# Order of work in the first feed-forward stage: SiLU and gated products at the head of each round

**Profile.** How to read it: one execution, slowest core, us unless ns; L and a number is a source line. 1 busy time by engine, 2 the same in 40 slices (tenths; PEclk the granted TensorE clock), 3 DMA queues, 4 the chain that set the end, 5 groups by cost and what they waited for, 6 DMA issues and landing times. The chain is left out here.

```text
span 1953.9 us, 31959 instructions
## 1 busy us (share of the span) xinstructions
PE 1519.8 (78%) x10754; PEld 1121.8 (57%) x10754; DVE 1280.9 (66%) x5217; ACT 1053.7 (54%) x2516; POOL 671.5 (34%) x786
## 2 busy tenths in 40 slices
PE   4656999999999999969333970599999999732496
PEld 3543676767667677648223970456666666422495
DVE  4453777677777767755651546688888888674253
ACT  3324777676676767622111420489888988611232
POOL 2232555554554545520373661000000000046465
PEclk8886999999999999989656995599999999955798
DMA  4700000000000000000112542000000000011352
GB/s 148 168 1 1 1 1 2 1 1 1 2 1 1 2 1 1 2 13 1 57 34 69 119 56 52 1 2 2 1 2 1 1 2 1 23 43 34 86 119 30
DMA packets 75649, 52.88 MB, mean 27 GB/s; under 512 B 6424, under 2 KB 69658, under 8 KB 75488
## 3 DMA queue, kind: packets, MB, share of 16 engines
q1 hardware_dynamic: 59184, 40.03, 7.4%
q0 software_dynamic: 15616, 10.23, 3.8%
q10 hardware_dynamic: 688, 0.59, 0.1%
HBM read 28.25 MB, written 26.26 MB: 28 GB/s over the span
## 5 line engine op out<-in xcount | busy, mean ns | idle before, releaser
L799 POOL TENSOR_TENSOR a0prob<-a0prob,a0inv 128x512 f32<-128x512 f32 (+3 forms) x512 | 349.8, 720 | 333.8 <-DVE a0inv L1003 333.8
L947 ACT ACTIVATE a0prob<-a0prob,a0nm 128x512 f32<-128x512 f32 (+3 forms) x512 | 281.7, 554 | 35.0 <-DVE a0nm L996 34.8
L1398 ACT ACTIVATE a1prob<-a1prob,a1nm 128x256 f32<-128x256 f32 (+3 forms) x512 | 248.9, 553 | 5.7 <-DVE a1nm L1484 5.7
L1484 DVE CUSTOM_DVE_ANT_0 a1prob<-a1ps,a1bias 128x512 f32<-128x512 f32 (+3 forms) x512 | 229.9, 486 | 24.4 <-issue 24.3
L996 DVE CUSTOM_DVE_ANT_0 a0prob<-a0ps,a0bias 128x512 f32<-128x512 f32 (+3 forms) x512 | 231.3, 482 | 1.6 <-issue 1.4
L1254 PE MATMUL a1pt<-ident,a1prob 128*128 128x128 f32 x1280 | 188.4, 282 | 27.9 <-DVE a1PT L1493 19.4
L841 PE MATMUL a0pt<-ident,a0prob 128*128 128x128 f32 x1280 | 180.5, 280 | 5.8 <-POOL a0prob L799 5.1
L1254 PEld LDWEIGHTS a1pt<-ident,a1prob 128*128 128x128 f32 x1280 | 142.9, 142 | 72.5 <-DVE a1PT L1493 26.8
L841 PEld LDWEIGHTS a0pt<-ident,a0prob 128*128 128x128 f32 x1280 | 140.5, 141 | 49.3 <-POOL a0prob L799 18.5
L1621 POOL MEMSET m2wg<- 128x128 f32 x1 | 0.2, 204 | 475.4 <-POOLq L72 475.4
L849 PE MATMUL a0pm<-a0PT,a0V 128*64 128x512 f32 (+3 forms) x1024 | 157.9, 444 | 0.0
(11 more groups left out here) (377 smaller groups left out, 3524.1 us busy)
## 6 DMA issues: line engine op xcount, KB each, us to landing
m1w<-in_W SPq DMA_DIRECT2D x24, 256.0 KB, 3.6
m2w<-in_W SPq DMA_DIRECT2D x24, 256.0 KB, 3.7
slots<-blank SPq DMA_DIRECT2D x16, 330.0 KB, 7.6
m1in<-slots SPq DMA_DIRECT2D x8, 330.0 KB, 3.3
m2in<-slots SPq DMA_DIRECT2D x8, 330.0 KB, 3.7
skew<-a0rows SPq DMA_DIRECT2D x1, 2056.0 KB, 9.5
a0bias<-skew SPq DMA_DIRECT2D x1, 2048.0 KB, 8.2
summed<-x SPq DMA_DIRECT2D x1, 2048.0 KB, 9.1
```

Source lines behind the costliest of these rows:

```text
L799: c = nc.gpsimd.tensor_tensor(s, s, inv[n % 2][a][:, i:i + 1].broadcast_to([P, (i + 1) * P]), ALU.mult)
L947: nc.scalar.activation(s, s, ACT.Exp, bias=negmax[n % 2][a][:, i:i + 1], scale=-1.0, accum_out=total[n % 2][a][:, i:i + 1]).then_inc(exp_o ...
L1398: nc.scalar.activation(s, s, ACT.Exp, bias=negmax[n % 2][a][:, i:i + 1], scale=-1.0).then_inc(exp_ok, 1)
L1484: nc.vector.tensor_tensor_reduce(out=prob[n % 2][a][:, START[i]:START[i] + w], in0=bank[:, at:at + w], in1=bias[:, n % G4 * G4 + a, S - w: ...
```

**Old kernel.**

| what | us |
|---|---|
| median of 3 runs (1953.43 to 1953.62) | 1953.5 |
| profiled execution | 1955.69 |
| its span in the trace | 1953.9 |
| busy TensorE / VectorE / ScalarE / GpSimd, whole span | 1519.8 / 1280.9 / 1053.7 / 671.5 |
| last instruction of the stage ends (155.5), first product of the attention starts | 158.1 |

**Task.**

```python
x = x + 0.5 * ffn(layernorm(x))        # this stage; x is 4096 rows of 128
x = x + attention_0(layernorm(x))      # norm, weights and bias of it are prepared in this stage
x = x + 0.5 * ffn(layernorm(x))
x = x + 0.5 * moe(layernorm(x)); x = x + attention_1(layernorm(x)); x = x + 0.5 * moe(layernorm(x))

# ffn: weights are integers / 127, hidden width 384
h = silu(einsum('bsd,hd->bsh', x, wg)) * einsum('bsd,hd->bsh', x, wu)
return einsum('bsh,dh->bsd', h, wd)
```

**Modification.** Inside a round, ScalarE and VectorE take SiLU and gated products of the present group first, and the norm work of other groups behind. The norm of the next layer is turned one round later (g - 4 in place of g - 3), and its high and low parts come two rounds after its normalise (g - 5). At the start VectorE does the second statistics and the Newton steps ahead of part of the weight conversion. The fill of the left part of the bias table moves from ScalarE to GpSimd, and the small table copy there comes earlier.

```diff
@@ GpSimd
                         prep.rows_left(pool)
+                        prep.rows_table(pool)
                         before.power(pool, 3)
@@
                         pool.wait_ge(made, 6)
-                        prep.rows_table(pool)
+                        prep.left(pool)
                         before.power(pool, 4)
@@ TensorE
-                            if g >= 3:
-                                after.turn(pe, g - 3)
+                            if g >= 4:
+                                after.turn(pe, g - 4)
                         down(GROUPS - 1)
-                        for g in range(GROUPS - 3, GROUPS):
+                        for g in range(GROUPS - 4, GROUPS):
                             after.turn(pe, g)
@@ ScalarE
                         before.normalise(act, 2)
-                        act.wait_ge(w_in, 48)
-                        for g in range(GROUPS + 4):
-                            if g >= 4:
-                                after.high(act, g - 4)
+                        for g in range(GROUPS + 5):
+                            if g < GROUPS:
+                                silu(g)
+                            if g + 3 < GROUPS:
+                                before.normalise(act, g + 3)
+                            if 2 <= g < 5:
+                                prep.high(act, g - 2)
+                            if g >= 5:
+                                after.high(act, g - 5)
                             if 3 <= g < GROUPS + 3:
                                 after.normalise(act, g - 3)
-                            if g + 3 < GROUPS:
-                                before.normalise(act, g + 3)
-                            if g < GROUPS:
-                                silu(g)
-                            if g == 1:
-                                prep.left(act)
-                            if 2 <= g < 5:
-                                prep.high(act, g - 2)
                             if g + 2 < GROUPS:
                                 before.high(act, g + 2)
@@ VectorE
                         read(0)
+                        read(1)
+                        before.newton(dve, 0)
                         dve.wait_ge(w_in, 48)
                         nc.vector.tensor_scalar(wf[:], wi[:], ...)
+                        before.newton(dve, 1)
                         dve.wait_ge(w_ok, 1)
                         nc.vector.tensor_copy(wh[:], wf[:, 0:2, :])
-                        before.newton(dve, 0)
-                        read(1)
                         dve.wait_ge(w_ok, 2)
                         nc.vector.tensor_tensor(wl[:], ...)
                         before.low(dve, 0)
-                        before.newton(dve, 1)
                         read(2)
                         before.low(dve, 1)
                         before.newton(dve, 2)
-                        for g in range(GROUPS + 4):
-                            if g >= 4:
-                                after.low(dve, g - 4)
+                        for g in range(GROUPS + 5):
+                            if g < GROUPS:
+                                gated(g)
+                            if g in (1, 3):
+                                before.newton(dve, (g - 1) // 2 + 3)
                             if g in (3, 5, 7, 9):
                                 after.newton(dve, (g - 3) // 2)
-                            if g in (1, 3):
-                                before.newton(dve, (g - 1) // 2 + 3)
-                            if g < GROUPS:
-                                gated(g)
                             if g in (0, 2):
                                 read(g // 2 + 3)
+                            if g >= 5:
+                                after.low(dve, g - 5)
+                            if 1 <= g <= GROUPS:
+                                add(g - 1)
                             if g + 2 < GROUPS:
                                 before.low(dve, g + 2)
-                            if 1 <= g <= GROUPS:
-                                add(g - 1)
@@ the fill of the left part
-                def left(act):
-                    act.wait_ge(r_in, 32)
-                    nc.scalar.activation(bias[:, :, 0:S - BAND + 1], tab[:, :, 0:1].broadcast_to(...), ACT.Copy)
+                def left(pool):
+                    pool.wait_ge(r_in, 32)
+                    nc.gpsimd.tensor_copy(bias[:, :, 0:S - BAND + 1], tab[:, :, 0:1].broadcast_to(...))
```

More of the change, by code:

```diff
@@ L712, in scale_query @@
                     nc.gpsimd.tensor_scalar(w_sb[:, 0, :], w_sb[:, 0, :], scale, None, ALU.mult).then_inc(q_ok, 1)
-                def left(act):
-                    act.wait_ge(r_in, 32)
-                    nc.scalar.activation(bias[:, :, 0:S - BAND + 1], tab[:, :, 0:1].broadcast_to([P, H, S - BAND + 1]),
-                                         ACT.Copy).then_inc(left_ok, 1)
+                def left(pool):
+                    pool.wait_ge(r_in, 32)
+                    nc.gpsimd.tensor_copy(bias[:, :, 0:S - BAND + 1],
+                                          tab[:, :, 0:1].broadcast_to([P, H, S - BAND + 1])).then_inc(left_ok, 1)
                 def high(act, i):
```

**Forecast.** It took the first stage as adding wholly to kernel time, bounded by TensorE's waits for gated products behind SiLU, not by TensorE itself. Terms of 4, 4, 11, 8, 6 and 2 us, less 1, were summed as about 35: 1918 us, between 1906 and 1931.

**Effect.** Run time went down by 2.2%.

The changed kernel takes 1911.4 us (median of four runs, 1910.4 to 1912.7) against 1953.6 us for the kernel before beside it: ratio 0.9783, with a 95% interval of 0.9766 to 0.9800, or 42 us less. The forecast was 1918 us, between 1906 and 1931 us.

What follows compares the result with a forecast made beforehand.

Steps and rivals of the forecast that it cites:

- What the stage loses the kernel loses: End of first stage: attention's first projection follows the norm's last low part by a barrier, so any shortening shortens the kernel.
- TensorE waits for gated products, and they wait for SiLU behind the norm: First stage, up to 108 us: TensorE waits 41.2 us for gated products; SiLU stands in ScalarE's queue behind other groups' norm work.
- 4 us at the start: Ahead of the first SiLU: one normalise of two (1.6 us) and VectorE's weight conversion and second statistics (about 2.4 us) go.
- 11 us where SiLU of group 3 waited: Long round at 51.6 us: scaled-query wait (7.8 us) stays, SiLU may follow the high half at 64.0, not 75.1: 11 us.
- 4, 8 and 6 us ahead of SiLU of groups 1, 5 and 7: Round 0 and rounds at 87.8 and 117.2 us: SiLU starts earlier, saving 4, 8 and 6 us.
- Nothing in the other rounds: Intervals to SiLU of groups 2, 4 and 6: counted as 0 us gain.
- 2 us at the end: Last norm, 131.7 to 155.5 us: keeps its chain of Newton step, normalise, turn, high, low; gains 2 us.
- 1 us back for the copy of 3.6 us that moved to GpSimd: GpSimd's queue: the moved copy lies ahead of power and scale and can hold up a Newton step; 1 us lost.
- Nothing for the clock: TensorE's clock in the first stage: no gain or loss counted.
- The way to slower: Late norm work stalls TensorE's turns in each of eight rounds, 5 us more than waits removed: about 1960 us; slower 0.02.

**Why the prediction was right, and where its sum fell short.**

The prediction said faster, 1918 us, and the kernel took 1911.4 us, 42 us less than before. **The main cause is the place of SiLU and of the gated products in the queues of ScalarE and VectorE.** Before, they stood behind norm work of other groups that waits for a Newton step. With the change but both norms put back ahead of them the kernel took 1941.4 us, and the first stage (the feed-forward layer, 158.1 us before) was 34.3 us longer than with the whole change, of the 44.3 us that the change had taken from it.

- *What the stage loses the kernel loses.* Right. The attention's first product starts at 113.8 in place of 158.1 us, and from there to the end it is 1796.2 us, 1795.8 before.
- *TensorE waits for gated products, and they wait for SiLU behind the norm.* Right. Its wait for them in the stage fell from 48.9 to 15.6 us. With the next layer's norm alone ahead of SiLU again the kernel took 1934.0 us and that wait was 35.2 us; with the group's own norm alone ahead it took 1920.3 us and the wait was 24.9 us. The next layer's norm matters about twice as much (24.7 us of the stage against 12.1). Part of the wait behind it is GpSimd's: two operations of the Newton step ahead of SiLU of group 5 took 2.29 and 2.26 us beside GpSimd's subtractions, in place of 0.17 us each. Another likely reason, which no run isolates, is that its Newton step waits for down product, add, statistics and power, on three engines.
- *4 us at the start, 2.4 from VectorE and 1.6 from one normalise less ahead of SiLU.* Right: the first SiLU comes 4.4 us earlier. With the new start and the moved fill alone, in the old rounds, it came 2.8 us earlier; the other 1.6 us are lost again when only the group's own norm goes back ahead of SiLU.
- *11 us where SiLU of group 3 waited, with the wait for the scaled query left.* Right: 11.2 us, and ScalarE still waits 6.3 us for these weights of the attention, which GpSimd scales.
- *4, 8 and 6 us ahead of SiLU of groups 1, 5 and 7, as a normalise and a low part would still stand between.* These terms were too small; this is the step that failed. Norm work does still stand between two SiLU calls in ScalarE's queue, but it is done by the time TensorE has made the next gate products: ahead of SiLU of group 5 the last of it starts at 71.2 us, and the gate products end at 71.6. SiLU of these groups now starts 0.0 to 0.1 us behind the end of its gate products, and the intervals shrank by 6.3, 11.0 and 7.3 us. That is 6.6 us that the sum lacked.
- *Nothing in the other rounds.* Too small as well: SiLU of group 4 had stood behind two normalises of 1.6 us, and its interval shrank by 2.1 us; that of group 6 shrank by 0.8 us.
- *2 us at the end, where the last norm keeps its chain.* Right: the last low part ends 22.0 us behind SiLU of group 7, 23.8 before.
- *1 us back for the copy of 3.6 us that moved to GpSimd.* The mechanism was there and larger: a Newton operation that takes 0.16 us alone took 2.67 us while the copy ran, and SiLU of group 2 then started 2.5 us behind its products. It paid all the same: with the old start and the copy back in ScalarE's queue the stage was 4.0 us longer. What the copy's move alone is worth was not run. With this 1 us taken off, the terms make 34 us and not the 35 of the sum; the stage lost 44.3.
- *Nothing for the clock.* Not tested by itself. The granted clock in the stage rose from 0.81 to 0.90, and TensorE's busy time fell from 79.5 to 72.5 us. Before, the third chunk's products of groups 0, 1, 3, 5 and 7 ran at the lower of the two levels, 1.2 GHz, after waits of 5.3 to 15.9 us (granted clock 0.50 from 30.4 to 34.0 us), and with them some or all of the down products behind; after, only those of groups 0 and 3 (0.50 from 26.0 to 29.0 and from 55.1 to 57.8 us). The down products of a group take 4.1 us at that level and 2.8 at the upper one. How much of this lies on the path is open; the lag of SiLU behind its products, 37.5 us less in sum, and the start, 4.4 us, leave 2.4 us of the 44.3 as the balance of all else.
- *The way to slower: late norm work stalls TensorE's turns in every round.* It did not come to that: the wait of TensorE ahead of the next layer's turns is 9.1 us in the whole stage, 7.3 of it behind the last SiLU; it was 8.8 us before. With these turns one round earlier the kernel took 1916.6 us and TensorE waited 14.1 us there for normalised rows: the later turn keeps that wait small and is worth some 5 us by the medians, but is not what freed TensorE.

**What to carry to other kernels.**

In an in-order queue, put what feeds the busiest next engine at the head of a round, and work for later groups behind it, above all if that work waits for a chain through other engines. For the sum, read how long the operation starts behind the end of the very product it consumes (here 47.1 us over seven groups). All of that can come off where the queue's other work is done before the next product is ready. A remainder belongs in the estimate only where it is not: here 9.6 us stayed, 5.4 of it behind the weights that GpSimd still had to scale. Work deferred in this way must also be consumed later (here the turns, one round on), or the wait moves to the engine that consumes it.

**What the runs showed of the hardware.**

The norm's small tiles lie in SBUF, the up product that a gated product reads in PSUM. A VectorE product of two SBUF tiles of 128x8 took 0.16 us alone, and 2.67 us when it started 0.95 us into GpSimd's copy of 3.60 us; it ended with the copy. A gated product, with one operand in PSUM, took 0.69 us beside the same copy, no more than elsewhere. Here are both in the timeline of the changed kernel:

```profile
34.80 3.60 POOL L714 COPY a0bias<-a0rel 128x4096 f32<-128x4096 f32 x1
...
35.15 0.69 DVE L450 TENSOR_TENSOR f1hid<-f1act,f1pu 128x512 f32<-128x512 f32 x1 [1.22 <-PE f1pu L370]
...
35.75 2.67 DVE L218 TENSOR_TENSOR f1nt<-f1nrs 128x8 f32<-128x8 f32 x1
38.45 0.17 DVE L220 TENSOR_TENSOR f1nt<-f1nt,f1nve 128x8 f32<-128x8 f32 x1
```

The Trainium skill, in "SBUF — State Buffer", section "SBUF: two separate sides", states that VectorE and GpSimd share a pair of ports as an exclusive lock, which a VectorE operation with two SBUF inputs also needs against a GpSimd operation that reads SBUF. The trace agrees: 2.67 us for the two-tile product, 0.69 us for the one with a PSUM operand. In the same way two such products took 2.29 and 2.26 us in the kernel before, from 99.44 to 104.03 us, beside two GpSimd subtractions from 99.37 to 104.00 us. In these cases the size of the small operation said nothing of its cost; what counted was how much of the other engine's instruction was still to run.
